# At the entry of a masked attention on one Trainium2 core: the partition maximum by transpose, a new order on GpSimd, four copies moved on ScalarE

**Profiler page.** The page is one execution under the profiler, slowest core; times in us unless marked ns, Lnnn a source line. Parts: engine busy times, 40 slices in busy tenths (PEclk is TensorE's granted clock), DMA queues, the critical chain, the costliest instruction groups (busy, mean ns, idle before and its releaser), DMA issues.

```text
span 1746.8 us, 22234 instructions
## 1 busy us (share of the span) xinstructions
PE 1658.6 (95%) x8529; PEld 1376.8 (79%) x8529; DVE 1376.0 (79%) x1513; ACT 1236.9 (71%) x1247; POOL 234.3 (13%) x259
## 2 busy tenths in 40 slices
PE   7999999999999999946999999999989999999996
PEld 6787787878888887735999999999878866767885
DVE  6888887778878887754787787878768878787897
ACT  6777667666767766746778777878758767777675
POOL 0000000000000000147333333333440000000000
PEclk9999999999999999968999999999999999999998
DMA  9999999899989997933333333333359967758895
GB/s 391 364 358 370 357 341 367 288 360 359 354 303 373 364 375 271 337 130 151 145 145 136 130 134 137 142 145 146 131 207 350 352 209 240 283 192 290 320 334 189
DMA packets 63136, 461.61 MB, mean 264 GB/s; under 512 B 6672, under 2 KB 10928, under 8 KB 11312
## 3 DMA queue, kind: packets, MB, share of 16 engines
q1 hardware_dynamic: 63024, 460.14, 71.6%
HBM read 458.00 MB, written 2.11 MB: 263 GB/s over the span
## 4 chain that ended last, share of the span: by engine, by line
PE 70%; DVE 11%; DMA 9%; ACT 6%; issue 3%; POOL 1%; DVEq 0%; ACTq 0%; SPq 0%; POOLq 0%
PE ps L1155 14%; PE ps L1148 13%; PE ps L1150 13%; DMA raw<-adjT 9%; DVE aL L775 6%; PE ps L1234 6%; ACT aH L468 5%; PE ps L1249 3%; PE ps L1251 3%; PE ps L1250 3%; PE ps L1219 3%; PE ps L1221 3%; PE ps L1220 3%; DVE ptL L953 1%; PE ps L1322 1%
## 5 line engine op out<-in xcount | busy, mean ns | idle before, releaser
L775 DVE TENSOR_TENSOR aL<-raw,aH 128x2048 fp32r<-128x2048 f32 x360 | 823.3, 2291 | 191.9 <-ACT aH L468 186.2
L468 ACT ACTIVATE aH<-raw 128x2048 fp32r<-128x2048 f32 x360 | 689.3, 1918 | 276.2 <-PE ps L1150 144.1
L1148 PE MATMUL ps<-aH,yH 128*128 128x512 f32 x1472 | 409.0, 400 | 13.8 <-ACT aH L468 13.4
L1155 PE MATMUL ps<-aL,yH 128*128 128x512 f32 x1472 | 400.9, 394 | 12.4 <-DVE aL L775 12.0
L1150 PE MATMUL ps<-aH,yL 128*128 128x512 f32 x1472 | 395.3, 391 | 0.0
L1155 PEld LDWEIGHTS ps<-aL,yH 128*128 128x128 f32 x1472 | 272.2, 188 | 87.9 <-DVE aL L775 33.6
L1148 PEld LDWEIGHTS ps<-aH,yH 128*128 128x128 f32 x1472 | 271.3, 189 | 80.5 <-issue 20.7
L1150 PEld LDWEIGHTS ps<-aH,yL 128*128 128x128 f32 x1472 | 277.2, 188 | 59.1
L953 DVE TENSOR_TENSOR ptL<-ps,ptH 128x512 fp32r<-128x512 f32 x256 | 176.5, 690 | 89.3 <-ACT ptH L600 87.0
L600 ACT ACTIVATE ptH<-ps 128x512 fp32r<-128x512 f32 x192 | 114.3, 595 | 85.3 <-PE ps L1234 79.3
L410 POOL TENSOR_SCALAR raw<-raw 128x2048 f32<-128x2048 f32 x64 | 122.4, 1912 | 270.8 <-ACT raw L514 270.5
(11 more groups left out here) (144 smaller groups left out, 1676.7 us busy)
## 6 DMA issues: line engine op xcount, KB each, us to landing
raw<-adjT SPq DMA_DIRECT2D x364, 1024.0 KB, 6.4
raw<-adj SPq DMA_DIRECT2D x30, 2048.0 KB, 8.0
raw<-adj SPq DMA_DIRECT2D x4, 1024.0 KB, 6.7
kept<-adjT SPq DMA_DIRECT2D x4, 1024.0 KB, 16.7
xT<-norms SPq DMA_DIRECT2D x1, 2048.0 KB, 6.6
out<-xrow SPq DMA_DIRECT2D x8, 256.0 KB, 4.7
xrow<-x_rows SPq DMA_DIRECT2D x1, 1024.0 KB, 14.6
xrow<-x_rows SPq DMA_DIRECT2D x1, 768.0 KB, 8.9
```

Of the source, the lines that this page charges most:

```text
L468: nc.scalar.activation(a_tiles(q, t)[0], a_source(q, t), ACT.Copy).then_inc(aH_ready, 1)
L775: dve.tensor_tensor(low, a_source(q, t), high.bitcast(F32), ALU.subtract).then_inc(aL_ready, 1)
L1148: pe.matmul(b, block(yH, k), high[:, c], start=(k == 0), stop=False)
L1155: ins = pe.matmul(b, block(yH, k), low[:, c], start=False, stop=(k == NB - 1))
```

**Timings so far.**

- median of 3 runs: 1746.17 us (1743.38 to 1747.38)
- the profiled execution: 1748.61 us, its span 1746.8 us
- PE busy: 1658.6 us, 95% of the span
- DVE busy: 1376.0 us, 79%
- ACT busy: 1236.9 us, 71%
- POOL busy: 234.3 us, 13%
- mean granted clock of PE: 0.983 of 2.4 GHz

**Task.**

```python
x = layernorm(x + adj @ (f2 * (adj @ (relu(adj @ (f1 * (adj @ (x @ W1)))) @ W2))))
norm = norm2(x, axis=1)
cos = beta * (x @ x.T) / (norm @ norm.T + 1e-07)
x = layernorm(x + softmax(cos + (1.0 - adj) * -1e9, axis=1) @ x)
x = layernorm(x + gru_cell(relu((adj @ x) @ W_msg.T + b_msg), x))
x = layernorm(x + x @ W_self + (adj @ x / clip(sum(adj, 1), 1.0)) @ W_neigh)
```

**Modification.** Four things, all at the entry.

1. The maximum over the partitions no longer comes from POOL. PE transposes the column `umax` into one row of PSUM bank 6 (`O_BANK`), DVE reduces that row of 128 numbers and makes the flag in partition 0. PE waits for it (`umax_all`) before `unit_turn` of chunk 6, which writes the same bank.
2. POOL's order: only `normalise` of chunks 2 and 3 and the two left masks stand before the unit rows of chunk 6; the right mask of row 0 comes behind them. Then the staging of the second super block (`stage_unit(1, 0)`, `stage_unit(1, 1)`) and its first masks are put between the `normalise` and `low_of_x` calls.
3. `low_of_x` of chunks 4 to 7 now comes last of these.
4. On ACT the four `high_of_x` of chunks 4 to 7 leave the exponentials of row 0 and stand in the first `super_block` at k = 1, 3, 5, 7.

```diff
@@ gpsimd @@
-            for h in range(2):
-                normalise(1, X1_BY_ACT + h)
-                for r in range(2 - h):
-                    mask_bias(r, h, 2 * h + r + 1)
-            pool.wait_ge(umax_ready, 1)
-            pool.partition_all_reduce(umax[:, 1:2], umax[:, 0:1], D, RMAX).then_inc(umax_all, 1)
+            normalise(1, X1_BY_ACT)
+            mask_bias(0, 0, 1)
+            mask_bias(1, 0, 2)
+            normalise(1, X1_BY_ACT + 1)
             pool.wait_ge(rstd_ready, 2)
             pool.wait_ge(unitT_done, HBK)
...
             ins.then_inc(unit_by_pool, 1)
+            mask_bias(0, 1, 3)
             mask_bias(1, 1, 4)
...
-            for c in range(X1_BY_ACT, BK):
+            normalise(1, HBK)
+            low_of_x(4, X1_BY_ACT)
+            pool.wait_ge(unitL_ready, BK)
+            stage_unit(1, 0)
+            normalise(1, HBK + 1)
+            low_of_x(4, X1_BY_ACT + 1)
+            stage_unit(1, 1)
+            for h in range(2):
+                mask_bias(0, h, 5 + h)
+            normalise(1, HBK + 2)
+            normalise(1, HBK + 3)
+            for c in range(HBK, BK):
                 low_of_x(4, c)
-                if c + 2 < BK:
-                    normalise(1, c + 2)
-
-            pool.wait_ge(unitL_ready, BK)
-            for sbi in range(1, NSB):
+                if c == HBK + 1:
+                    for h in range(2):
+                        mask_bias(1, h, 7 + h)
+
+            for sbi in range(2, NSB):
@@ scalar, super_block @@
+                    if not before and k < 2 * HBK and k % 2 == 1:
+                        high_of_x(1, HBK + k // 2)
@@ scalar, the exponentials of the first super block @@
                     exponent(r, r, c)
-                    if r == 0:
-                        high_of_x(1, HBK + c)
@@ vector @@
+            dve.wait_ge(umaxT_done, 1)
+            dve.tensor_reduce(umax[0:1, 1:2], ps[0:1, O_BANK, 0:D], AX.X, ALU.max).then_inc(umax_all, 1)
             dve.wait_ge(umax_all, 1)
-            link(dve.tensor_scalar(flag[:], umax[:, 1:2], PRODUCT_SAFE, None, ALU.is_gt))
+            link(dve.tensor_scalar(flag[0:1, :], umax[0:1, 1:2], PRODUCT_SAFE, None, ALU.is_gt))
@@ tensor @@
+            pe.transpose(ps[0:1, O_BANK, 0:D], umax[:, 0:1], ident).then_inc(umaxT_done, 1)
             pe.transpose(ps[0:NB, OT_BANK, 0:D], unorm[:], ident).then_inc(unormT_done, 1)
...
             pe.wait_ge(unit_by_pool, 1)
+            pe.wait_ge(umax_all, 1)
             unit_turn(HBK + 2)
```

More of the change, by code:

```diff
@@ L238, in build @@
         umax_ready = sem("umax_ready")
+        umaxT_done = sem("umaxT_done")
         umax_all = sem("umax_all")
```

**Predicted.** PE, busy 95% of the span, was taken to lose time at the entry waiting for POOL. 24.4 us earlier, minus 2.0 (clock) and 0.3 (late mask), gives 22.1 less: 1724.1 us, range 1719.5 to 1728.5.

**After the run.** Run time went down by 1.3%.

The changed kernel takes 1722.06 us in the median of 4 runs (1714.88 to 1723.58); before, 1745.45 (1743.38 to 1747.38, 4 runs). The ratio is 0.9866, its 95% interval 0.9843 to 0.989: 23.4 us less between the medians. Forecast were 1724.1 and 22.1 us less.

The account below looks back on a forecast made before the run.

Parts of the forecast that it names:

- Two holes: Entry: PE waits for POOL 13.5 us for unit rows of chunk 6 and 16.1 us for the staged operand wL.
- The COPY, 1.7 us: DVE's COPY of rstd at the entry, held by POOL's third mask: 0.18 instead of 1.88 us, 1.7 us earlier.
- The chain from the first score on, "unchanged": Scores and mask_chunks of the first super block keep their timing, so the first exponential starts 15.0 us earlier, at 774.5.
- rival 3: PE's clock better during first scores and at the restart: gain 24 to 25, 1721 to 1722 us; chance 0.08.
- The row's landing as what comes last: Before `degrees(2, 0)`: adj row lands at 782.5, 8.1 us after issue, last or nearly; ACT's seven exponentials end at 782.4.
- What is given back, 2.3 us: Behind the remaining PE hole before super block 1: 2.0 us lost to half clock, 0.3 to a late POOL mask.
- rival 1: DVE's and POOL's unit rows hold each other: at most 2.14 us, gain 20.0, time 1726.2 us; chance 0.12.
- rival 2: A mask or adj row comes later than worked out, 1 to 3 us each: 1725 to 1728 us; chance 0.10.
- rival 4: Only the unit-row hole closes; PE still waits for wL or mask: about 1731 us, chance 0.03; no gain, 0.01.
- rival 5: Flag above 0.7 makes each of 128 `mask_chunk` run its correction: over 100 us slower, 1850 or above; chance 0.02.
- (b): POOL's later work pushed back, left mask of row 1 1.2 us late: 0.3 us lost, bounds 0 and 2.
- (a): PE restarts at half clock behind the remaining hole before super block 1: 2.0 us lost, bounds 0 and 2.6.

Follow-up runs that it names:

- experiment 1: Kernel before, with only the maximum over partitions moved to PE transpose and DVE reduce; POOL's order and ACT's copies stay: median 1730.17 us, ratio 0.9924.
- experiment 2: Changed kernel with the reduction of umax back on POOL, ahead of the unit rows of chunk 6: median 1734.12 us, ratio 0.9929 to the kernel before.
- experiment 3: Changed kernel with the right mask of row 0 ahead of POOL's unit rows again: first row maximum of super block 2 at 71.0 us, against 69.3; not timed.
- first profile: First profiled execution of the changed kernel, 1714.88 us; its last mark (first row maximum of super block 2, from ACT's square root of the norms' second half) at 69.3.
- second profile: Changed kernel run again unchanged in a later session: median 1720.04 us, ratio 0.9863 to the kernel before, first row maximum of super block 2 at 70.2 us.
- experiment 5: Changed kernel with 28 unread matmuls filling PE's wait for the first mask_chunk of super block 1: first row maximum of super block 2 at 68.9 us; not timed.
- experiment 6: Changed kernel with POOL's left mask of row 1 of super block 1 ahead of low_of_x of chunks 4 and 5: last mark 69.7 us; not timed.
- experiment 8: Changed kernel with both the 28 unread matmuls and the earlier left mask of row 1: last mark 67.5 us, median 1717.58 us, ratio 0.9854 to before.
- experiment 4: Changed kernel with ACT's copies of chunks 4 and 5 back behind the first two exponentials of row 0: last mark 73.4 us; not timed.
- experiment 9: Changed kernel with super block 1's rows loaded in early halves, `degrees(2, 0)` behind the first exponential, ACT's other work spread, POOL's order matched: median 1714.84 us, ratio 0.9846 to before.
- experiment 10: The kernel of experiment 9 again, beside the changed kernel on one chip: median 1715.06 us against 1720.04, ratio 0.9834 to the kernel before.

**Why the prediction was right, point by point.**

**Two holes, and where each comes from.** Right. Experiments 1 and 2 close one hole each and give 12.4 and 8.9 us (the second with the COPY's 1.7 in it).

**The COPY, 1.7 us.** Right, and the explanation was the right one: experiment 3 brings the 1.88 us back, and moves the marks behind by 1.65 to 1.73.

**The added work.** The transpose took 0.37 us (0.40 estimated), the reduce 0.27 (0.3, bounds 0.15 to 1.23). The first mask_chunk came at 6.3, as worked out. PE's new wait cost nothing.

**The chain from the first score on, "unchanged".** A little pessimistic. The first score was 0.2 us later than forecast; `mask_chunk(0, 0)` ends 0.1 us before it, and PE goes into it from the sixteen transposes without a pause, so the rows do not say which of the two set it. But the clock rose some 0.9 us behind the first score and not 3.5 us behind it, as before (780.38 and 783.90), and the third mask_chunk started 2.2 us behind the first score, not 3.0. So the first exponential came 0.6 us earlier than forecast, and `degrees(2, 0)` 0.4. This is the first half of rival 3.

**The row's landing as what comes last.** A tie, as the prediction says ("or nearly"). In the first profile the row took 8.3 us instead of 8.1, and ACT would have been ready 0.2 us before; in the second, and in experiments 5, 6 and 8, `degrees(2, 0)` starts when the exponential ahead of it ends, so ACT comes last. Experiment 4 shows the same: exponentials 3.9 us later put `degrees(2, 0)` 3.7 us later. Experiment 9, where both are taken away, moves it by 6.7 us, and the last mark by 4.3.

**What is given back, 2.3 us.** Right in size and in its two terms. The changed kernel is 24.8 us ahead at `scores(1, 4)` and 22.8 at the last mark, so 2.0 are given back; 3.2 in the second profile, from 25.1 to 21.9. The first row maximum of super block 1 parts this. Up to there 1.4 us are lost in the first profile and 2.5 in the second, and nothing in experiments 5 and 8, where the clock stays up: this is the clock, 2.0 in the forecast, bounds 0 and 2.6. Behind it 0.6 to 0.7 are lost in either profile, and 0.2 in experiments 6 and 8, where the mask is early: so some 0.4 are the late mask, 0.3 in the forecast. That the two terms may be added holds for a kernel that has both, since the mask's lateness was worked out with the clock's loss already taken off. It does not say what removing one of them gives: with the clock up and the mask late, 1.8 us are lost behind the first row maximum (experiment 5).

**The four copies at nothing.** Not contradicted: with fill and mask in place (experiment 8) no wait of PE for ptL is left, with the four copies in ACT's queue.

**The rule weighed, and rival 1.** DVE's eight unit rows took 2.30 us beside POOL's, against 2.14 alone; POOL's four 3.28 against 3.15. The 2.30 is just over the 2.2 that the prediction names as a sign for rival 1, but the pair costs 0.2 us and not 2.1. The Trainium skill (GPSIMD Engine Reference, Key points) names contention with VectorE instructions in a 2-port mode; a float32 `tensor_scalar` with two operands read per partition showed almost none of it here, the COPY of 16 columns showed all of it, for as long as POOL's instruction on 2048 columns lasted.

**The rivals 2, 4, 5.** The landing was late by 0.2 us, the left mask of row 1 by 1.5 (1.2 worked out), within the case forecast; wL and the first masks of super block 1 were in time; the correction of mask_chunk did not run.

**The median.** 1722.06 against 1724.1. By the marks the gain is 22.8 and 21.9 us in the two profiles, on either side of the 22.1 forecast; that the medians show 23.4 is within the runs' spread.

**Two sums that do not come out.** The likeliest case with its bounds is given as 1721.5 to 1726.5; with the 2 us of (b), the 2.6 of (a) and the dear reduce it reaches from 1721.8 to 1727.3, still inside the range taken. In rival 5, 460 us of work against 370 us of free time make some 90 us more and not over 100. Nothing else was built on either.

**What to carry to other kernels.**

Read a hole from its far end: the engine that is waited for may be 13% busy and still be late, because its queue holds work that nobody needs yet. Order such an engine's queue by who waits, and take from other engines' queues what waits for it, in one edit, since one half alone may stand still (here by the order in the code; no run tried it). What small delays behind a hole give when they are removed need not add up (here 1.3 and 0.5 apart, 2.7 together): take both away before you say what either costs. And compare such a run with a profile whose clock behaved alike, or the clock is taken for the edit.

**What the runs showed of the hardware that I had not expected.**

The time that the granted clock needs to come back differs between executions of one kernel with the same work: 0.50 for some 2.9 us behind the hole in the first profile of the changed kernel, for 5.2 us in the second, and 5.1 and 3.8 us behind the two holes of before. The last marks of the changed kernel differ by 0.9 us. Whether it falls differs too: behind a pause of PE of 2.5 us it fell in one of two profiles of the same kernel (experiments 9 and 10). Filling the pause with unread matmuls kept the clock at 1.00 in both kernels that did it.

One cross-partition maximum of 128 numbers on GpSimd showed 0.4 us of work and, around it, 13.4 us of "issue" in the kernel before and 13.0 in experiment 2; the transpose and reduce that replace it take 0.37 and 0.27.

The passes ahead of the entry, unchanged in all kernels, put the square root anywhere between 748.7 and 757.9 us of the span, and ACT's wait for tiles up to 735 us was 44.9 to 103.6 us. The two do not go together: with 78 to 79 us of such waits the square root stood at 749.6 in one profile (experiment 9) and at 756.3 in another (experiment 6). Why it moves is not shown by these runs.
